# Expert token groups of 512 instead of 256 in a fused attention and mixture-of-experts layer

### What is the reference?

```python
def _lmlp(x, W1, b1, W3, b3, W2, b2):
    a = jax.nn.silu(_llinear(x, W1, b1)[..., 1:])       # first product
    s = a * _llinear(x, W3, b3)[..., 1:]                # first product, gate
    h = jnp.concatenate([_time(s), s], axis=-1)         # _time: sqrt(sum(s*s) + 1)
    return _llinear(h, W2, b2)                          # second product

def step(y, packed):
    W1, b1, W3, b3, W2, b2, wt, hit = packed
    out = _lmlp(xt, W1, b1, W3, b3, W2, b2)
    z = _lresnet(y, out, wt[:, None])
    return (jnp.where(hit[:, None], z, y), None)
y, _ = jax.lax.scan(step, y0, (We1, be1, We3, be3, We2, be2, w_te.T, hit_te.T))
z = _lmlp(xt, Ws1, bs1, Ws3, bs3, Ws2, bs2)
out = _lresnet(y, z, 1.0)
```

### What was edited?

The experts are called with groups of 512 tokens: four groups of 512 in place of eight of 256. Their W1 results take all of psA and their W3 results all of psB, s1_dbuf is off for them, so each group's sum is emitted right behind the group, and each group's slice of `s_sf` is 2048 wide. The W1 copy (L921) goes in two pieces of 1024 columns. The order of the four output areas of the second product becomes psA low, psA high, psB low, psB high. The input tiles `s_xtb` double in size; to make room, the attention weights move to the scope that is freed after the attention, and the hit mask `s_hit` is kept in bf16. The shared expert keeps its groups of 256.

```diff
-    s_hit = es.enter_context(st("s_hit", [128, NT * 16], F32))
+    s_hit = es.enter_context(st("s_hit", [128, NT * 16], BF16))
...
+    s_wqb = esA.enter_context(st("s_wqb", [128, 8 * H], BF16))
...
-    s_xtb = esF.enter_context(st("s_xtb", [128, 2 * 8 * GRP], BF16))
+    s_xtb = esF.enter_context(st("s_xtb", [128, 2 * 8 * 512], BF16))
...
-                   s1_dbuf=True, prefetch=None):
+                   s1_dbuf=True, prefetch=None, grp=GRP):
...
-                        s1r[:, it * GRP:(it + 1) * GRP],
+                        s1r[:, it * grp:(it + 1) * grp],
...
-            for it0 in range(0, nit, 4):
-                nb = min(4, nit - it0)
+            ipc = max(1, 1024 // grp)
+            for it0 in range(0, nit, ipc):
+                nb = min(ipc, nit - it0)
...
-            for tt in range(2):
-                lt = g * 2 + tt
+            ntt = grp // 128
+            for tt in range(ntt):
+                lt = g * ntt + tt
...
-                    g_ps1[0] = (tzz, tob)
+                    if po < 2:
+                        g_ps1[0] = (tzz, tob)
+                    else:
+                        g_ps3[0] = tzz
...
-        psab = [psA, psB]
-        ps1_of = lambda g: psab[g % 2][:, 0:1024]
-        ps3_of = lambda g: psab[g % 2][:, 1024:2048]
+        ps1_of = lambda g: psA[:, :]
+        ps3_of = lambda g: psB[:, :]
         po2 = [lambda lo, hi: psA[:, lo:hi],
+               lambda lo, hi: psA[:, 1024 + lo:1024 + hi],
                lambda lo, hi: psB[:, lo:hi],
-               lambda lo, hi: psA[:, 1024 + lo:1024 + hi],
                lambda lo, hi: psB[:, 1024 + lo:1024 + hi]]
...
-                                 skip_w=True, prefetch=pf)
+                                 skip_w=True, prefetch=pf, s1_dbuf=False,
+                                 groups=tuple(range(HALF // 512)), grp=512,
+                                 sfs=2048)
```

More of the change, by code:

```diff
@@ L245, in build_nc @@
     s_sqs = es.enter_context(st("s_sqs", [128, D], BF16))
[L246 to L249, removed]
     s_gw = es.enter_context(st("s_gw", [128, 8 * 16], F32))
@@ L322, in build_nc @@
     t_consts = [ld(s_gw[:, :], d_gw)]
[L323 to L337, removed]
     if stop_after == "W":
@@ L366, in build_nc @@
     s_gm = esA.enter_context(st("s_gm", [128, 2 * 128], BF16))
+    s_wqb = esA.enter_context(st("s_wqb", [128, 8 * H], BF16))
+    s_wkb = esA.enter_context(st("s_wkb", [128, 8 * H], BF16))
+    s_wvb = esA.enter_context(st("s_wvb", [128, 8 * H], BF16))
+    s_wob = esA.enter_context(st("s_wob", [H, D], BF16))
+    t_aw = []
+    for dsrc, dst in ((d_wq, s_wqb), (d_wk, s_wkb), (d_wv, s_wvb)):
+        tin = kb.op("Y", lambda y, s=dsrc: y.dma_start(out=s_wst[:, 0:512], in_=s),
+                    after=(prev[0],), inc=chL[0], k=16)
+        tcv = kb.op("G", lambda gp, d=dst: gp.tensor_copy(out=d[:, :], in_=s_wst[:, 0:512]),
+                    after=(tin,), inc=chGc)
+        prev[0] = tcv
+        t_aw.append(tcv)
+    tin = kb.op("Y", lambda y: y.dma_start(out=s_wst[:64, 0:1024], in_=d_wo),
+                after=(prev[0],), inc=chL[0], k=16)
+    tcv = kb.op("G", lambda gp: gp.tensor_copy(out=s_wob[:, :], in_=s_wst[:64, 0:1024]),
+                after=(tin,), inc=chGc)
+    prev[0] = tcv
+    t_aw.append(tcv)
+    t_consts += t_aw
     t_on1 = kb.op("G", lambda g: g.memset(s_on1[:, :], 1.0), inc=chGc)
@@ L883, in ffn_expert @@
             sfo = (g - g0) * sfs
-            xsl = s_xtb[:, pg * 8 * GRP:(pg + 1) * 8 * GRP]
+            xsl = s_xtb[:, pg * 8 * grp:(pg + 1) * 8 * grp]
             txt = kb.op("Y", lambda y, g=g, xsl=xsl, HB=HB: y.dma_start(
                 out=xsl,
-                in_=d_xt[:, :, HB + g * GRP:HB + (g + 1) * GRP]
+                in_=d_xt[:, :, HB + g * grp:HB + (g + 1) * grp]
                 .rearrange("k p n -> p k n")),
@@ L899, in ffn_expert @@
                                  t.matmul(
-                        s1r[:, it * GRP:(it + 1) * GRP],
+                        s1r[:, it * grp:(it + 1) * grp],
                         wsl[:, w1o + k * stride1 + it * 128:
                             w1o + k * stride1 + it * 128 + 128],
-                        xsl[:, k * GRP:(k + 1) * GRP],
+                        xsl[:, k * grp:(k + 1) * grp],
                         start=(k == 0), stop=(k == 7)), after=af,
@@ L910, in ffn_expert @@
                                  t.matmul(
-                        s3r[:, it * GRP:(it + 1) * GRP],
+                        s3r[:, it * grp:(it + 1) * grp],
                         wsl[:, w3o + k * stride1 + it * 128:
                             w3o + k * stride1 + it * 128 + 128],
-                        xsl[:, k * GRP:(k + 1) * GRP],
+                        xsl[:, k * grp:(k + 1) * grp],
                         start=(k == 0), stop=(k == 7)), after=af,
@@ L917, in ffn_expert @@
             g_xt[pg] = tmm3
-            for it0 in range(0, nit, 4):
-                nb = min(4, nit - it0)
+            ipc = max(1, 1024 // grp)
+            for it0 in range(0, nit, ipc):
+                nb = min(ipc, nit - it0)
                 tcp1 = kb.op("V", lambda v, it0=it0, nb=nb, s1r=s1r:
                              v.tensor_copy(
-                    out=s_s1f[:, 0:nb * GRP],
-                    in_=s1r[:, it0 * GRP:(it0 + nb) * GRP]),
+                    out=s_s1f[:, 0:nb * grp],
+                    in_=s1r[:, it0 * grp:(it0 + nb) * grp]),
                     after=(tmm1, g_s1f[0]), inc=chV)
@@ L927, in ffn_expert @@
                                       s.activation(
-                        out=s_a[:, it * GRP:(it + 1) * GRP],
-                        in_=s_s1f[:, (it - it0) * GRP:(it - it0 + 1) * GRP],
+                        out=s_a[:, it * grp:(it + 1) * grp],
+                        in_=s_s1f[:, (it - it0) * grp:(it - it0 + 1) * grp],
                         func=AF.Silu, bias=bsl[:, it:it + 1]),
@@ L936, in ffn_expert @@
                                  v.tensor_scalar(
-                    out=s_s3b[:, it * GRP:(it + 1) * GRP],
-                    in0=s3r[:, it * GRP:(it + 1) * GRP],
+                    out=s_s3b[:, it * grp:(it + 1) * grp],
+                    in0=s3r[:, it * grp:(it + 1) * grp],
                     scalar1=bsl[:, nit + it:nit + it + 1], scalar2=None,
@@ L943, in ffn_expert @@
             t_smul[g] = kb.op("V", lambda v, sfo=sfo, nit=nit: v.tensor_tensor(
-                out=s_sf[:, sfo:sfo + nit * GRP],
-                in0=s_a[:, 0:nit * GRP], in1=s_s3b[:, 0:nit * GRP],
+                out=s_sf[:, sfo:sfo + nit * grp],
+                in0=s_a[:, 0:nit * grp], in1=s_s3b[:, 0:nit * grp],
                 op=ALU.mult),
@@ L948, in ffn_expert @@
             tsq = kb.op("S", lambda s, sfo=sfo, nit=nit, pg=pg: s.activation(
-                out=s_sq[:, pg * 2048:pg * 2048 + nit * GRP],
-                in_=s_sf[:, sfo:sfo + nit * GRP], func=AF.Square),
+                out=s_sq[:, pg * 2048:pg * 2048 + nit * grp],
+                in_=s_sf[:, sfo:sfo + nit * grp], func=AF.Square),
                 after=(t_smul[g], g_sq[pg]), inc=chS)
@@ L955, in emit_sum @@
                     tsum = kb.op("T", lambda t, it=it, s3r=s3r, g=g: t.matmul(
-                        s3r[0:1, 0:GRP], s_on1[:, :],
-                        s_sq[:, (g % 2) * 2048 + it * GRP:
-                             (g % 2) * 2048 + (it + 1) * GRP],
+                        s3r[0:1, 0:grp], s_on1[:, :],
+                        s_sq[:, (g % 2) * 2048 + it * grp:
+                             (g % 2) * 2048 + (it + 1) * grp],
                         start=(it == 0), stop=(it == nit - 1)),
@@ L963, in emit_sum @@
                 t_sumcp[g] = kb.op("V", lambda v, g=g, s3r=s3r: v.tensor_copy(
-                    out=s_sums[0:1, g * GRP:(g + 1) * GRP],
-                    in_=s3r[0:1, 0:GRP]),
+                    out=s_sums[0:1, g * grp:(g + 1) * grp],
+                    in_=s3r[0:1, 0:grp]),
                     after=(tsum, g_time), inc=chV)
@@ L980, in ffn_expert @@
         tq = kb.op("S", lambda s: s.activation(
-            out=s_timeb[0:1, g0 * GRP:(glast + 1) * GRP],
-            in_=s_sums[0:1, g0 * GRP:(glast + 1) * GRP],
+            out=s_timeb[0:1, g0 * grp:(glast + 1) * grp],
+            in_=s_sums[0:1, g0 * grp:(glast + 1) * grp],
             func=AF.Sqrt, bias=c_one[0:1, :]),
@@ L1005, in ffn_expert @@
                             pob(nh * 512, nh * 512 + wnh),
-                            s_sf[:, sfo + kt * GRP + tt * 128:
-                                 sfo + kt * GRP + tt * 128 + 128],
+                            s_sf[:, sfo + kt * grp + tt * 128:
+                                 sfo + kt * grp + tt * 128 + 128],
                             wsl[:, w2o + kt * NSH + nh * 512:
@@ L1015, in ffn_expert @@
                         pob(nh * 512, nh * 512 + wnh),
-                        s_timeb[0:2, g * GRP + tt * 128:g * GRP + tt * 128 + 128],
+                        s_timeb[0:2, g * grp + tt * 128:g * grp + tt * 128 + 128],
```

(4 more changed lines are left out.)

### What did one profiled run look like?

One profiled execution on the slowest core, in us unless ns is written; L12 is line 12 of the kernel. 1 busy time (PEld: TensorE's weight loads), 2 busy tenths in 40 slices (PEclk: granted clock), 3 DMA queues, 4 the chain that ended last, 5 costly groups with the idle time before them and its releaser, 6 DMA issues.

```text
span 7108.3 us, 86640 instructions; the slowest of 8 cores (7068.6 to 7108.3 us)
## 1 busy us (share of the span) xinstructions
PE 4622.1 (65%) x27904; PEld 2811.8 (40%) x27904; DVE 3758.7 (53%) x8672; ACT 3453.3 (49%) x6173; POOL 322.5 (5%) x238
## 2 busy tenths in 40 slices
PE   2322222388777887777886718877778877778672
PEld 2222222254444554444453405544445544445350
DVE  3444444355555555555554345555555555555434
ACT  2222223255565555556554335556665555565434
POOL 2332210000000000000000000000000000000000
PEclk6555555588888888878887858888888888788786
DMA  5656751211111111112111032111111111121102
GB/s 201 221 215 226 236 170 57 93 56 50 44 44 62 55 55 47 44 44 66 53 33 50 14 119 66 53 49 44 44 66 55 53 44 44 44 69 33 55 15 92
DMA packets 371414, 547.20 MB, mean 77 GB/s; under 512 B 48338, under 2 KB 327250, under 8 KB 357394
## 3 DMA queue, kind: packets, MB, share of 16 engines
q1 hardware_dynamic: 350226, 358.49, 15.9%
q0 software_dynamic: 20736, 183.18, 7.2%
HBM read 438.62 MB, written 103.00 MB: 76 GB/s over the span
## 4 chain that ended last, share of the span: by engine, by line
ACT 34%; PE 32%; DVE 18%; issue 10%; DMA 3%; DVEq 1%; ACTq 1%; SPq 1%; POOL 0%; POOLq 0%
ACT s_sqs L1032 9%; ACT s_sqs L1057 9%; ACT s_y L1090 8%; PE psA L899 5%; PE psB L899 5%; PE psB L910 5%; PE psA L910 5%; PE p_s1C L899 2%; DMA s_x<-x2sp 2%; DVE s_c L375 2%; DVE s_c L1080 2%; PE p_gate L750 2%; ACT s_c L1071 2%; PE p_s3C L910 2%; ACT s_sq L948 1%
## 5 line engine op out<-in xcount | busy, mean ns | idle before, releaser
L1004 PE MATMUL psB<-s_we,s_sf 128*128 128x512 bf16 (+1 forms) x2048 | 686.0, 495 | 312.5 <-DVE s_w L1045 312.5
L1004 PE MATMUL psA<-s_we,s_sf 128*128 128x512 bf16 (+1 forms) x2048 | 685.1, 494 | 279.3 <-DVE s_w L1045 257.8
L1090 ACT ACTIVATE s_y<-s_w,s_c 128x1024 f32<-128x1024 f32 x544 | 624.4, 1148 | 356.3 <-DVE s_c L1080 353.2
L927 ACT ACTIVATE s_a<-s_s1f,s_beb 128x256 bf16<-128x256 f32 x1152 | 490.9, 496 | 530.8 <-DVE s_s1f L921 529.7
L899 PE MATMUL psA<-s_xtb,s_we 128*128 128x256 bf16 x4096 | 540.6, 297 | 226.5 <-DMA s_xtb<-xtsp 168.8
L948 ACT ACTIVATE s_sq<-s_sf 128x1024 bf16<-128x1024 bf16 (+1 forms) x272 | 301.1, 1107 | 762.8 <-DVE s_sf L943 745.7
L910 PE MATMUL psA<-s_xtb,s_we 128*128 128x256 bf16 x4096 | 536.9, 296 | 169.8 <-DVE s_w L1045 169.8
L1032 ACT ACTIVATE s_sqs<-s_b 128x1023 bf16<-128x1023 bf16 x544 | 575.3, 1057 | 98.1 <-DVE s_b L1029 97.0
L1057 ACT ACTIVATE s_sqs<-s_w 128x1023 bf16<-128x1023 f32 x544 | 566.7, 1042 | 0.5
L899 PEld LDWEIGHTS psA<-s_xtb,s_we 128*128 128x128 bf16 x4096 | 426.7, 107 | 349.6 <-issue 270.4
L910 PEld LDWEIGHTS psA<-s_xtb,s_we 128*128 128x128 bf16 x4096 | 432.8, 106 | 257.9 <-issue 177.3
(11 more groups left out here) (172 smaller groups left out, 6528.6 us busy)
## 6 DMA issues: line engine op xcount, KB each, us to landing
s_xtb<-xtsp SPq DMA_DIRECT2D x272, 512.0 KB, 3.9
s_we<-wec SPq DMA_DIRECT2D x32, 3326.8 KB, 12.6
s_wst<-wexp POOLq DMA_DIRECT2D x48, 1664.0 KB, 9.1
wec<-s_wsb POOLq DMA_DIRECT2D x48, 832.0 KB, 4.4
s_x<-x SPq DMA_DIRECT2D x64, 512.0 KB, 4.9
s_wst<-wexp POOLq DMA_DIRECT2D x16, 1661.5 KB, 9.3
x2sp<-s_x SPq DMA_DIRECT2D x32, 512.0 KB, 2.6
s_x<-x2sp SPq DMA_DIRECT2D x32, 512.0 KB, 4.2
```

What stands on the lines that cost most here:

```text
L927: s.activation(out=s_a[:, it * GRP:(it + 1) * GRP], in_=s_s1f[:, (it - it0) * GRP:(it - it0 + 1) * GRP], func=AF.Silu, bias=bsl[:, it:it + ...
L1004: wnh=wnh, pob=pob: t.matmul(pob(nh * 512, nh * 512 + wnh), s_sf[:, sfo + kt * GRP + tt * 128: sfo + kt * GRP + tt * 128 + 128], wsl[:, w2 ...
L1090: s.activation(out=ysl, in_=zsl, func=AF.Identity, scale=rcol),
```

### How long did it take before?

| What | Value |
|---|---|
| median of 5 runs (lowest to highest) | 7295.49 us (7107.4 to 7431.75) |
| profiled execution: time, span of its slowest core | 7109.84 us, 7108.3 us |
| busy share of the span: TensorE, VectorE, ScalarE | 65%, 53%, 49% |
| the chain that ended last: ScalarE, TensorE, VectorE | 34%, 32%, 18% |
| L899 and L910 matmuls on psB: mean, idle before them in the whole run | 273 ns each, 3.5 us and 0.0 us |
| L1032, L1057, L1090 on ScalarE (per tile of the second product) | 1057, 1042, 1148 ns each, x544 |

### What was predicted before the run?

The prediction took the experts' first products as bound by TensorE, which would now wait for the chain: +27.4 us a pass, by 32 passes +880 us, from 7110 to 7990 us; with longer executions 8030 us, range 7900 to 8230.

### Faster or slower?

The edit cost 12.1% of the run time.

| What | Before | After |
|---|---|---|
| median of all runs | 7184.4 us (10 runs) | 8224.67 us (6 runs) |
| ratio after to before, 95% interval | | 1.1215 [1.1179, 1.1251] |
| profiled execution | 7109.84 us | 7960.94 us |
| span of its slowest core | 7108.3 us | 7959.4 us |

The kernel became 12% slower, 851.1 us in the spans.

The account below looks back on a forecast made before the run.

Parts of the forecast that it names:

- That the first products are bound by TensorE, and that the chain on VectorE and ScalarE was hidden because the sum came one group late: Expert stage before: first two products bound by TensorE alone, 60.9 us for eight groups, matmuls on psB waiting for nearly nothing.
- That the overlap goes because a group takes all of PSUM: Expert groups of 512 fill PSUM, so TensorE stands still through bias add, product, square and sum, 8.9 us with the sum.
- The sum for one pass, from VectorE's last use of the previous expert's tile to the second product, 88.3 us against 60.9: Expert first products: 7.0 + 8.9 + 3 x 24.27 + about 0.6, then -2 and +1; +27.4 us a pass.
- the half microsecond that was estimated: Expert bias adds: four 512-wide instead of eight 256-wide save some 0.5 us a group, -2 us a pass.
- the copy of the last sum: End of an expert's first products: copying the sum adds about 0.6 us to the pass.
- Fewer weight loads save nothing: Expert first products: columns to multiply stay the same and the stage already runs at one column rate; no gain.
- The slow restart of TensorE after the wait: First products after idle time, taken from the shared expert: 8.4 us instead of 7.0.
- The second product stays as it is: Experts' second product, bound by ScalarE's chain: no change in time.

### Why was the prediction right?

The main cause: in the changed kernel a group's sum of squares stands on TensorE's queue ahead of the next group's W1 product, and waits there for the chain of bias add (2.73 us), product (1.23) and square (1.91) on VectorE and ScalarE. TensorE stands still about 6.55 us a group, although the PSUM area that the next product needs was read out before that wait began. With that sum moved behind the next W1 product, and nothing else changed, the kernel took 7240.96 us instead of some 7961: 712 of the 851 us by which the change had lengthened the span are gone, and the idle time before the sums falls from 866.4 to 210.4 us.

The forecast was 7990 us, with an allowance for longer executions 8030 (7900 to 8230); the profiled execution took 7960.94 us. The steps, one by one:

- *That the first products are bound by TensorE, and that the chain on VectorE and ScalarE was hidden because the sum came one group late*: right. Before, TensorE idled 182.4 us before the sums of the experts; after, 866.4 us. The Trainium skill, "PSUM — Partial Sum Buffer", section "Engine vs sequencer instructions", says that matmuls start and complete in program order; the trace agrees, since the W1 product, whose area was free at 2514.08 us, started at 2525.25 us, behind the sum.
- *That the overlap goes because a group takes all of PSUM*: this step was stated too widely. The prediction put two things together, the size of a group and the sum's place on the queue. The size leaves no second half, but psA and psB are emptied at different times: with groups of 512 and the sum put between W1 and W3, the product of W1 runs over the chain (7 us against some 6.5), and a round (from one W1 product to the next) takes 15.85 us against 15.24 us for the same tokens before. The order is what costs: with groups of 256 on alternating halves and the sum emitted at once, the kernel took 8579.55 us, 1.2035 of before.
- *The sum for one pass, from VectorE's last use of the previous expert's tile to the second product, 88.3 us against 60.9*: the trace has 87.6 in that pass, and 88.0 against 61.9 in the mean of the passes. It was taken from the shared expert, which already ran in this form at 24.27 us a round; the experts' rounds came out at 22.8 to 23.6 us. The four bias adds of 512 took 2.73 us against 3.23 us for eight of 256, the half microsecond that was estimated. That the sum came so close is in part luck: the last three rounds took 69.7 us where the prediction's terms give 71.3, and the copy of the last sum 1.3 us where it put 0.6.
- *Fewer weight loads save nothing*: right; their busy time fell by 829.5 us, and W1 and W3 at the full clock still take 7.07 us for 512 tokens where two groups of 256 took 3.67 and 3.66 us each.
- *The slow restart of TensorE after the wait*: right. After a wait of 6.55 us the first weight loads of W1, one for each matmul of 512 columns, came 0.43 us apart, where 32 such matmuls take 7.07 us at the full clock: that is the lower of TensorE's two levels, 1.2 GHz, and a W1 product took 7.5 to 8.3 us instead of 7.0. With 26 added matmuls a group that keep TensorE at work through the wait, the granted clock was 1.00, the full 2.4 GHz, over three groups, W1 took 7.08 us, and the kernel 7764.32 us in one execution: about 200 us of the loss hang on the clock. The Trainium skill, "TensorE: Matmul & The Clock Gate", section "HAM oscillation — how this bites in real kernels", describes the same for waits on DMA, matmul bursts that restart at half rate after each wait; the granted clock of 0.87 over after's rounds against 1.00 before agrees.
- *The second product stays as it is*: right. Its matmuls (with the two rows of the time column) are busy 1797 us instead of 1749, but the stage, from its first matmul to VectorE's last use of its last tile, took 89.8 us in the mean instead of 89.5. On the page of after the chain that ended last runs there through ScalarE (L1035, L1060 and L1093, 23% of the span).

The 851 us can be split by the runs, in this order: 197 come back when added matmuls keep TensorE at work through the wait, a further 515 when the sum itself moves behind the next W1 product (7762.8 to 7247.4 us), and 139 remain. By place, the stretch of the first products grew by 26.1 us a pass, 835 us over 32 passes, and the stage of the second product by 0.3 us a pass, some 10 us. As TensorE's groups show it, 684 us are more waiting before the sums and 74 us longer sums; the busy time of the first products (2015 us before, 1981 after) cannot be compared so finely, since 2% of their records are missing after.

What remains with groups of 512 and the sum behind the next W1 product, 1.7% over before, was not taken apart by a run. Its trace shows a wait of 0.93 us for the copy of the sum ahead of three of a pass's four W3 products (89.4 us in all), and more idle time before the sums (210.4 us, all of it at the ends of the passes, against 182.4). Whatever the bf16 hit mask, the moved attention weights and the larger input tiles cost, net of what they may gain, is within these 139 us, for that run has them too.

### What carries over to other kernels?

A small matmul that depends on a long chain of other engines should stand on TensorE's queue behind independent work that is at least as long as that chain: here four matmuls, 1.02 us together at the full clock, held up the 7 us of W1 that could have run (W3 could not: the sum is written into its area). When tiles are made larger so that a double buffer no longer fits, look which buffer is free early and put that work into the gap; the order is a separate choice from the size, and was worth 9% here. A stage of the same kernel that already runs in the new form is a good price list: the shared expert's round gave this loss to within 4%.

### What did the runs show of the hardware?

Not expected was how much each restart costs when the waits come twice as often. With groups of 256 and the sum at once, TensorE idled 4.09 us a group, and the W1 product behind it took 5.12 and 5.32 us where it takes 3.67 us without a wait; over the run W1's matmuls were busy 344 us longer (1354 against 1010), a quarter of that loss. This is about 1.5 us for each of the 224 added waits, where 0.5 to 1 us had been expected. Added work that is thrown away can pay: 26 added matmuls a group, 745 us of them, held the full clock through such stretches and made the kernel with groups of 512 some 200 us faster, by one execution.
